# Last section's quantisation between its gates, down turns one tile ahead, first B loads before the barrier, decays before the first silu

## The edit

Four edits. (1) In the last section (b0 is None), DVE interleaves: two gate tiles, the scale of their quarter, the rounding of the quarter before. POOL divides quarter k + 1 before it finishes quarter k. A second scratch (`rounder`, in the attention's idle `pt`) lets a rounding start while the subtraction before the last is over. (2) There, PE issues `down_turn(i + 1)` before `down(i)`. (3) The first four B loads of a scan section are issued at the end of the section C before it, ahead of the barrier. For that `bs` lies over `xn1` and `tqx`, and two waits assure that these are done with. SP's wait for the stored head parts comes after the loads. (4) ACT computes the first two decays of a section M before the first silu. Everywhere else the instructions and their order are as before.

```diff
@@ SBUF layout: scan tiles
+            bs = [sb(f"bs{i}", [P, HALF], F32, sec) for i in range(RING)]
             sa = [sb(f"sa{i}", [P, HALF], F32, sec) for i in range(4)]
             hT = [sb(f"hT{i}", [P, 3, HALF], F32, sec) for i in range(2)]
-            bs = [sb(f"bs{i}", [P, HALF], F32, sec) for i in range(RING)]
@@ SBUF layout: tiles of C
             xn1 = sb("xn1", [P, TILES, P], F32, sec)
+            tqx = sb("tqx", [P, N], F32, sec)
             xnT1 = sb("xnT1", [P, TAPS - 1 + N], F32, sec)
             bc = sb("bc", [96, N], F32, sec)
             bch = [sb(f"bch{i}", [96, N], BF16, sec) for i in range(2)]
-            tqx = sb("tqx", [P, N], F32, sec)
@@ shared
+        def rounder(b0, k):
+
+            return tq[:, :] if b0 is not None or k % 2 == 0 else pt[0][:, :, :, :].rearrange("p h j q -> p (h j q)")[:, 0:2 * F]
@@ SP, C
                 if b1 is not None:
                     store_b(b1)
+                    sp.wait_ge(S["xnT1_p"], b1 * 2 + 2)
+                    settle(sp)
+                    sp.wait_ge(S["link1"], b1 * N_LINK1 + N_LINK1)
+                    settle(sp)
+                    for t in range(RING):
+                        load_b(b1, t)
+                if b0 is not None:
+                    sp.wait_ge(S["part_out"], b0 * 32 + 32)
+                    settle(sp)
@@ SP, heads_out
-                sp.wait_ge(S["part_out"], b0 * 32 + 32)
-                settle(sp)
@@ SP, M
-                if b1 is not None:
-                    for t in range(RING):
-                        load_b(b1, t)
@@ POOL, T: the loops over quarters become over(k) and back(k)
+                    pool.tensor_tensor(v, v, rounder(b0, k), ALU.subtract).then_inc(S["q_done"], 1)
...
+                if b0 is not None:
+                    for k in range(4):
+                        over(k)
+                    for k in range(4):
+                        back(k)
+                else:
+                    over(0)
+                    for k in range(4):
+                        if k < 3:
+                            over(k + 1)
+                        back(k)
@@ ACT, M
-                silu(0)
                 decay(0, 0)
                 decay(0, 1)
+                silu(0)
@@ PE, T
+                if b0 is None:
+                    first_pass(0)
+                    pe.wait_ge(S["hb_r"], nth("hb_r", b1 * TILES + TILES - 1))
+                    down_turn(0)
+                    for i in range(TILES):
+                        if i + 1 < TILES:
+                            down_turn(i + 1)
+                        down(i)
+                    return
@@ DVE, T: the bodies of the loops become gated(i), scale_of(k), round_off(k), result(i)
+                def round_off(k):
+                    f = b1 * 4 + k
+                    link, _ = chain("q_round", f * 3)
+                    dve.wait_ge(S["q_over"], f + 1)
+                    dve.wait_ge(S["q_done"], nth("q_done", 2 * (f - (1 if b0 is not None else 2))))
+                    rounding(dve, link, quarter(k), rounder(b0, k))
...
+                if b0 is None:
+                    for k in range(4):
+                        gated(2 * k)
+                        gated(2 * k + 1)
+                        scale_of(k)
+                        if k:
+                            round_off(k - 1)
+                    round_off(3)
+                    for i in range(TILES):
+                        result(i)
+                    return
```

More of the change, by code:

```diff
@@ L496, in each, with over, back @@
                     return v.unsqueeze(2).broadcast_to([P, 2 * F // BLK, BLK])
-                for k, v in enumerate(quarters):
+                def over(k):
+                    v = quarters[k]
                     pool.wait_ge(S["q_scale"], (b1 * 4 + k) * 3 + 3)
                     pool.tensor_tensor(blocks(v), blocks(v), each(rinv[:, k, :]), ALU.mult).then_inc(S["q_over"], 1)
-                for k, v in enumerate(quarters):
-                    f = b1 * 4 + k
+                def back(k):
+                    v, f = quarters[k], b1 * 4 + k
                     pool.wait_ge(S["q_round"], f * 3 + 3)
-                    pool.tensor_tensor(v, v, tq[:, :], ALU.subtract).then_inc(S["q_done"], 1)
+                    pool.tensor_tensor(v, v, rounder(b0, k), ALU.subtract).then_inc(S["q_done"], 1)
                     pool.wait_ge(S["q_done"], nth("q_done", 2 * f))
                     pool.tensor_tensor(blocks(v), blocks(v), each(amax[:, k, :]), ALU.mult).then_inc(S["q_done"], 1)
+                if b0 is not None:
[9 more added lines that the diff above has]
+                        back(k)
             sections(pool, M, T, C)
@@ L1377, in maxima, with gated @@
                                       negate=True).then_inc(S["max_r"], 1)
+                def gated(i):
+                    f = b1 * TILES + i
+                    dve.wait_ge(S["tg_r"], f + 1)
+                    dve.scalar_tensor_tensor(out=tg[i % 2][:, :], in0=tg[i % 2][:, :], scalar=1.0, in1=bank((6, 4)[i % 2])[:, 0:F],
+                                             op0=ALU.add, op1=ALU.mult).then_inc(S["tgg_r"], 1)
+                    dve.wait_ge(S["tgg_r"], nth("tgg_r", f))
+                    dve.wait_ge(S["gu_p"], nth("gu_p", f))
+                    dve.tensor_tensor(hb[:, i, :], tg[i % 2][:, :], bank(7)[:, 0:F], ALU.mult).then_inc(S["hb_r"], 1)
@@ new lines, in quarter, with scale_of @@
+                def quarter(k):
+                    return hb[:, 2 * k:2 * k + 2, :].rearrange("p i d -> p (i d)")
+                def scale_of(k):
+                    link, _ = chain("q_scale", (b1 * 4 + k) * 3)
+                    dve.wait_ge(S["hb_r"], nth("hb_r", b1 * TILES + 2 * k + 1))
+                    scales(dve, link, quarter(k), amax[:, k, :], rinv[:, k, :], 2e-12)
+                def round_off(k):
[4 more added lines that the diff above has]
+                    rounding(dve, link, quarter(k), rounder(b0, k))
@@ new lines, in result @@
+                def result(i):
+                    dve.wait_ge(S["dn_p"], nth("dn_p", b1 * TILES + i))
+                    dve.tensor_tensor(res[:, i, :], x1[:, i, :], bank(6 + i % 2)[:, 0:P], ALU.add).then_inc(S["res_r"], 1)
+                if b0 is None:
[9 more added lines that the diff above has]
+                    return
@@ L1379, in first_pass @@
                 def first_pass(s):
                     for i in range(TILES):
-                        f = None if b1 is None else b1 * TILES + i
                         maxima(s, i)
                         if b1 is not None and s == 0:
-                            dve.wait_ge(S["tg_r"], f + 1)
-                            dve.scalar_tensor_tensor(out=tg[i % 2][:, :], in0=tg[i % 2][:, :], scalar=1.0, in1=bank((6, 4)[i % 2])[:, 0:F],
-                                                     op0=ALU.add, op1=ALU.mult).then_inc(S["tgg_r"], 1)
-                            dve.wait_ge(S["tgg_r"], nth("tgg_r", f))
-                            dve.wait_ge(S["gu_p"], nth("gu_p", f))
-                            dve.tensor_tensor(hb[:, i, :], tg[i % 2][:, :], bank(7)[:, 0:F], ALU.mult).then_inc(S["hb_r"], 1)
+                            gated(i)
@@ L1390, in first_pass @@
                         if b1 is not None and s == 2:
-                            dve.wait_ge(S["dn_p"], nth("dn_p", f))
-                            dve.tensor_tensor(res[:, i, :], x1[:, i, :], bank(6 + i % 2)[:, 0:P], ALU.add).then_inc(S["res_r"], 1)
+                            result(i)
                 def split_max(s):
@@ L1409, in second_pass @@
                 def second_pass(s):
-                    if b0 is None and (b1 is None or s > 1):
-                        return
-                    quarters = [hb[:, 2 * k:2 * k + 2, :].rearrange("p i d -> p (i d)") for k in range(4)]
                     if b1 is not None and s == 0:
-                        for k, v in enumerate(quarters):
-                            link, _ = chain("q_scale", (b1 * 4 + k) * 3)
-                            dve.wait_ge(S["hb_r"], nth("hb_r", b1 * TILES + 2 * k + 1))
-                            scales(dve, link, v, amax[:, k, :], rinv[:, k, :], 2e-12)
+                        for k in range(4):
+                            scale_of(k)
                     for half in range(2):
@@ L1433, in second_pass @@
                         if b1 is not None and s < 2:
-                            f = b1 * 4 + 2 * s + half
-                            link, _ = chain("q_round", f * 3)
-                            dve.wait_ge(S["q_over"], f + 1)
-                            dve.wait_ge(S["q_done"], nth("q_done", 2 * (f - 1)))
-                            rounding(dve, link, quarters[2 * s + half], tq[:, :])
+                            round_off(2 * s + half)
                 for s in (0, 2):
```

## The program it belongs to

```python
xn = _layernorm(x)
x = x + banded_attention(xn, Wqkv, Wout) + experts(xn, wr, w1, w2)   # 16 heads, band of 64; 8 experts, top 2
xn = _layernorm(x)
x = x + state_space(xn, ...) + fp4_ffn(xn, w_gate, w_up, w_down)
...
# state_space: conv, silu, delta = clip(softplus(dt), 0.001, 0.1), then for 16 states
h = exp(delta * A) * h + delta * u * B_t ;  y += h * C_t
# fp4_ffn: every operand is quantised in blocks of 16, h too
h = silu(fp4(xn) @ fp4(w_gate).T) * (fp4(xn) @ fp4(w_up).T) ;  out = fp4(h) @ fp4(w_down).T
# fp4(v): scale = max|v| / 6 per block, v / scale rounded to the grid 0, .5, 1, 1.5, 2, 3, 4, 6, times scale
```

## The kernel as it stood

| | us |
|---|---|
| three runs, median | 1656.39 (1649.14 to 1658.58) |
| the profiled execution | 1667.77, span 1666.0 |
| busy in the span: PE, DVE, ACT, POOL | 1349.0, 1176.5, 763.7, 637.7 |
| mean granted TensorE clock | 0.926 |
| the chain that ended last | PE 49%, DVE 22%, issue 12%, ACT 6%, POOL 4%, DMA 4% |
| POOL's wait for bs loads, whole kernel | 216.9 in 7 waits |
| mean of one: up product half (L909), decay (L668), table load before a decay | 0.620, 0.689, 1.283 |
| B store to landing (median of 4) | 1.9 |

### Profiler output for the unedited kernel

One profiled execution on the slowest core, in us unless ns is written; L12 is line 12 of the kernel. 1 busy time (PEld: TensorE's weight loads), 2 busy tenths in 40 slices (PEclk: granted clock), 3 DMA queues, 4 the chain that ended last, 5 costly groups with the idle time before them and its releaser, 6 DMA issues.

```text
span 1666.0 us, 26271 instructions
## 1 busy us (share of the span) xinstructions
PE 1349.0 (81%) x8790; PEld 837.0 (50%) x8790; DVE 1176.5 (71%) x1993; ACT 763.7 (46%) x1161; POOL 637.7 (38%) x524
## 2 busy tenths in 40 slices
PE   4499987896988889988988789988988898845555
PEld 3256665643444567734544567634545676412224
DVE  2333456466999976559999765559999874479973
ACT  3322222547766242467755143567765244254321
POOL 4000000005989230008989040018988130056623
PEclk9699999999999999999999889999999999979985
DMA  6130003014111021013110021023110030022100
GB/s 157 52 56 1 0 16 59 3 40 114 57 46 45 14 38 40 2 63 114 54 45 27 17 43 33 2 76 103 54 49 20 3 58 17 0 77 70 57 0 13
DMA packets 54754, 72.27 MB, mean 43 GB/s; under 512 B 8293, under 2 KB 25597, under 8 KB 54565
## 3 DMA queue, kind: packets, MB, share of 16 engines
q1 hardware_dynamic: 49456, 68.40, 15.8%
q10 hardware_dynamic: 5156, 2.12, 0.5%
HBM read 61.36 MB, written 9.04 MB: 42 GB/s over the span
## 4 chain that ended last, share of the span: by engine, by line
PE 49%; DVE 22%; issue 12%; ACT 6%; POOL 4%; DMA 4%; SPq 2%; ACTq 1%; DVEq 1%; POOLq 0%
PE ps L909 9%; PE ps L922 5%; DVE xn L1312 5%; DVE hc L1324 3%; PE ps L803 3%; DVE negmax L1376 3%; PE ps L1066 3%; DMA ks<-parts_d 3%; PE ps L1082 3%; DVE x_in L1312 3%; PE ps L1068 3%; PE ps L980 3%; POOL y L458 2%; PE ps L981 2%; PE ps L944 2%
## 5 line engine op out<-in xcount | busy, mean ns | idle before, releaser
L468 POOL TENSOR_TENSOR dBu<-du,bs 128x512 f32<-128x512 f32 x256 | 326.7, 1281 | 254.9 <-DMA bs<-b_d 216.9
L909 PE MATMUL ps<-xnT,w1T 128*128 128x512 f32 (+1 forms) x768 | 384.8, 620 | 35.2 <-ACT sa L660 15.8
L668 ACT ACTIVATE ps<-delta,A_s 128x512 f32<-128x512 f32 x256 | 175.1, 689 | 180.3 <-DVE x_in L1312 120.1
L922 PEld LDWEIGHTS ps<-w2T,hT 128*128 128x128 f32 (+1 forms) x1536 | 199.9, 202 | 112.6 <-issue 67.0
L922 PE MATMUL ps<-w2T,hT 128*128 128x128 f32 (+1 forms) x1536 | 208.7, 289 | 37.6 <-DVE x L1297 36.0
L458 POOL TENSOR_TENSOR y<-y,hc 128x512 f32<-128x512 f32 x168 | 214.2, 1277 | 17.9 <-DVE hc L1324 17.3
L909 PEld LDWEIGHTS ps<-xnT,w1T 128*128 128x128 f32 (+1 forms) x768 | 130.7, 188 | 157.2 <-issue 113.9
L441 POOL COPY x<-x 128x1024 f32<-128x1024 f32 x4 | 4.1, 1036 | 500.0 <-DVEq L190 500.0
L1286 DVE TENSOR_TENSOR hT<-sa,ps 128x512 f32<-128x512 f32 (+1 forms) x192 | 130.5, 680 | 82.0 <-PE ps L909 60.4
L703 ACT ACTIVATE pt<-ps 128x1024 f32<-128x1024 f32 x128 | 130.0, 1022 | 115.3 <-PE ps L1068 115.3
L1376 DVE TENSOR_REDUCE negmax<-ps 128x4 f32<-128x1024 f32 x128 | 153.8, 1222 | 38.1 <-PE ps L981 37.0
(11 more groups left out here) (232 smaller groups left out, 2259.6 us busy)
## 6 DMA issues: line engine op xcount, KB each, us to landing
bs<-b_d SPq DMA_DIRECT2D x128, 256.0 KB, 3.3
qs<-parts_d SPq DMA_DIRECT2D x144, 64.0 KB
ks<-parts_d SPq DMA_DIRECT2D x144, 64.0 KB
parts_d<-part SPq DMA_DIRECT2D x8, 768.0 KB, 3.6
st<-in_L_ffn_w SPq DMA_DIRECT2D x16, 128.0 KB, 5.4
x_in<-in_L_attn_x SPq DMA_DIRECT2D x4, 512.0 KB, 4.7
out<-res SPq DMA_DIRECT2D x4, 512.0 KB, 3.3
st<-in_L_ffn_w SPq DMA_DIRECT2D x8, 176.0 KB, 5.8
```

Source lines behind the costliest of these rows:

```text
L468: pool.tensor_tensor(dBu[g][n_ % 2][:, :], du[:, g, tb * HALF:(tb + 1) * HALF], bs[n_ % RING][:, :], ALU.mult)\
L668: act.activation(decay_bank(g), delta[:, g, tb * HALF:(tb + 1) * HALF], ACT.Exp, scale=A_s[:, g, n_:n_ + 1]).then_inc(S["dA_r"], 1)
L909: pe.matmul(bank((2, 6)[k % 2] if gate else k % 2)[0:m, :], w1T[:, k // 3, gate * F + f0:gate * F + f0 + m], xnT[:, BAND + tb * HALF:BAND ...
L922: t = pe.matmul(bank(3)[:, s * P:(s + 1) * P], hT[e % 2][0:m, c, s * P:(s + 1) * P], w2T[0:m, e, c, :], start=(c == 0), stop=(c == 2))
```

## Timing with the edit

The edit saved 0.71% of the run time.

| | before | after |
|---|---|---|
| median of 16 runs each, us | 1657.13 | 1642.99 |
| lowest, highest, us | 1645.12, 1672.51 | 1635.14, 1653.75 |
| ratio after / before | | 0.9929, 95% interval 0.9906 to 0.9952 |
| profiled execution's span, us | 1666.0 | 1639.5 |
| mean granted TensorE clock | 0.926 | 0.933 |

The ratio of 0.9929 is 11.8 us of 1657, with an interval from 8.0 to 15.6. The kernel is faster, and its time lies in the range, but 20.8 us were forecast. The spans differ by 26.5 us, but the same kernel varies by 19 to 27 us between executions, so one span proves little. I therefore cut the profiles into sections, from one anchor to the next.

The account below looks back on a forecast made before the run. DVE was taken to bound the scan sections, a chain of waiting engines the last section. 14.4 us there plus 6.4 in the scan sections made 20.8, so 1656.4 would become 1635.6 us; range of 8 in 10: 1626 to 1648.

Parts of the forecast that it names:

- What bounds the kernel: DVE bounds the scan sections; in the last section a chain of engines waiting for each other sets the end.
- Quantisation beside the gates: Last section: interleaving gate tiles, scales and roundings on DVE makes the stretch to the fourth rounding's end 7.7 us shorter.
- The lock of the last rounding: Last section: the fourth rounding's third instruction, with two SBUF inputs, waits for POOL's instruction, at a price of 1 us.
- Turns ahead: Last section, PE: a tile takes 3.15 or 1.7 us, six tiles 12.5; last result 14.4 us sooner, quantisation's gain included.
- Rival C: Last section: PE stays at 1.2 GHz for the whole down pass; gain 7.5 + 6.4, time 1642.5 us; chance 0.11.
- Early loads, cover for the issue: End of section C: SP's issue of four B loads is hidden by 3.8 us before ACT's last gate activation ends.
- Last scan section: The scan section without experts: its first scan starts, and the section ends, 2.8 us sooner.
- First expert-and-scan section: 2.8 us shorter: 1.97 from the wait before the fourth up product, 0.9 from the fifth load.
- Second and third section: Second and third expert-and-scan sections: second scans move by 0.37 us each, so each section is 0.4 us shorter.
- the signs: First three scan sections: first scan 5 us sooner after the silu activations of C, second only 0.4 to 2.
- the scan sections' 6.4 us: Early B loads and decays first: 2.8 + 0.4 + 0.4 + 2.8 over four scan sections; bounds zero and 12.1.
- rival B: The scan sections return nothing; time 1642.0 us; chance 0.12.

Follow-up runs that it names:

- one_scratch: Changed kernel with one scratch instead of two for the last section's roundings, each waiting for the subtraction of the quarter before; a single time, 1645.17 us.
- two_early: Changed kernel with only the first two B loads early, the third and fourth behind the barrier ahead of the head transfers; ratio to before 0.9876.
- turn_only: Kernel before with one edit alone: in the last section TensorE turns a tile ahead of its down product; ratio to before 0.9907.
- mixed_pe: Changed kernel with fifth to eighth B loads each ahead of 9 head transfers, and the third up product behind the first spread of C; ratio to before 0.9891.
- scan_only: Kernel before with the two scan edits (early B loads, decays ahead of the first silu) and the old last section; ratio to before 1.0000.
- no_ahead: Changed kernel with turn and down product of a tile strictly in sequence in the last section, quantisation beside the gates kept; ratio to before 0.9915.

## Review

### Why the prediction was right or wrong, point by point

**What bounds the kernel: right.** The last section was a chain, and it gave nearly all of the gain.

**Quantisation beside the gates: right, 1 us too large.** Forecast: fourth rounding 34.6 us after the start, 7.7 less than before; measured 35.6, 6.7 less. A cycle of two gates, scale and rounding took 7.4, 8.0 and 7.4 us, forecast 7.2 each: the wait for an odd tile's up product was 0.59, 1.27 and 0.59 instead of 0.4. The 1.27 was at 1.2 GHz (granted clock 0.50 from 1606.53 to 1608.07), the 0.59 at the fast level. The bounds (29 to 36.4) held it.

**The lock of the last rounding: right.** Its third instruction took 1.96 us beside GpSimd's product of 1.55, and 0.89 where GpSimd was idle (one_scratch). The second took 1.89. The whole rounding took 4.4, forecast 4.3. The lock cost 1.07 us, forecast 1. The rule of the Trainium skill, SBUF — State Buffer, section "Who interferes with whom", that a VectorE instruction with two SBUF inputs and a GpSimd instruction that reads SBUF exclude each other, agrees with that row.

**Turns ahead: right, 2 us too small.** A tile at 1.2 GHz took 3.11 (forecast 3.15), at 2.4 GHz 1.44 (forecast 1.7: the turn of 0.33 was halved as said, but the first part of a product took 0.45, not 0.71, when the turn ran ahead of it). The clock rose in the second of the six tiles after the first result, a tile sooner than assumed. From the fourth rounding's end to the last result's: 10.7 us, forecast 12.8 (12.5 from the first result), 19.5 before. Two sums in this term don't come out of their own parts: two tiles of 3.15 and four of 1.7 are 13.1, not 12.5, and six tiles at 1.2 GHz would leave a gain of 8.0, not 7.5. The term as a whole: 15.6 against 14.4. It came so close partly by luck: its first half was 1.0 too large and its second 2.2 too small. Rival C fell.

**Early loads, cover for the issue: right.** In the first scan section SP had issued its four loads 5.2 us before ScalarE's last gate activation ended (3.8 forecast).

**Last scan section: right.** 2.8 forecast, 3.4 in the pair of profiles; over all kernels 129.5 with early loads (10 profiles) and 132.7 without (4), so 3.2. It comes from the loads alone.

**First expert-and-scan section: right sum, wrong reason.** I put 1.97 us on the fourth up product and 0.9 on the fifth load. In two_early the section took 173.1; in turn_only, which has the order of before, but a fifth load in time, 173.4. So all that the scan edits did there beside the load was worth some 0.3 us, and the fifth load's 5.28 us of waiting about 2.8. That the sum came out was luck.

**Second and third section: wrong.** -0.4 each was forecast, +3.8 and +2.0 came. The step that failed is the sentence "The 36 head transfers of the scan section start 3.6 us sooner, and so does the fifth load". I let the transfers take as long as before. From the first head transfer's issue to the product that waited for the fifth load it was 19.7 us before (746.39 to 766.06, with the four B loads on the way too) and 27.1 after (731.90 to 758.96, without them). Counted from the last gate activation, the fifth load was issued 2.7 us sooner (13.5 instead of 16.2), but its product started 5.0 us later (27.2 instead of 22.2), and the fifth state's first scan at 28.5 instead of 26.3 (760.26, and 770.22 in the earlier trace rows). The early scans had not made the load more urgent there: with it in time (two_early) that scan starts at 26.3 too. The margin was there to be read: in the first section the load was already late. With the load in time (two_early), the two sections came out at 173.9 and 173.5, 0.1 and 0.4 under those of before: without that step the forecast of 0.4 each would about have stood.

All 42 expert-and-scan sections of the 14 kernels show it. GpSimd's wait for the fifth load was at most 2 us in 27 of them; these took 172.8 to 174.1 us, but for one of 175.5. In the other 15 the wait was 2.8 to 10.2 us and the section 174.6 to 182.9. Sorted by ScalarE's order instead, the sections don't part: with the load in time both orders give 173 to 174.

**A step that I left out.** I said that silu 1 would meet TensorE where it was just free, and didn't see that the third up product waits for silu 0 (two banks). With the decays first that silu ended 1.8 us later (4.9 us after the last gate activation in the second section, 3.0 before). TensorE waited 0.8 to 1.2 us for it (in the second section its clock was at 0.50 until 740.40), and VectorE 4.45, 4.45 and 2.47 us at the first spread of C. The wait ahead of the fourth up product was gone, but that product didn't come sooner, and nor did the second state's scans: forecast 2.0, 0.4 and 0.4 us sooner, they came 1.3 and 1.7 us later and 0.8 sooner. The first scans came 3.8, 2.7 and 2.7 us sooner (the signs named 5), so all of their lead was lost there in two of the three sections. Repaired (mixed_pe, second scans 10.3 to 10.4 us after the last gate activation), it was worth 1.7 us in three sections. Why a section is 173 to 174 us long whether its second scans come at 10.3 or at 13.2 us isn't shown.

**Sum.** By sections -16.2 us, by the median -14.1, by the ratio -11.8; forecast -20.8. The term that was mis-sized is the scan sections' 6.4 us. They returned nearly nothing (0.6 by the two profiles, 1.0000 by scan_only), because the fifth load's delay in the second and third section took back what the first and last gave. That was rival B's number, and the median, 1642.99, lies nearer to rival B's 1642.0 than to the forecast of 1635.6; the mechanism is one that rival B didn't name.

### What to carry to other kernels

When a load moves ahead, look at the first one that does not: it keeps its place in the queue behind everything else. A queue's speed read from one stretch need not hold when what stands ahead of it changes, so leave a margin, or put the short transfer that someone waits for ahead of the long batch that nobody does. And where TensorE works in a loop of turn, copy, product, issue the next turn first: it takes a wait of 0.6 us out of each tile here, at either clock level.

### What the runs showed of the hardware that I had not expected

- Equal DMA transfers (36 of 64 KB from DRAM to SBUF, issued at the same pace) moved 88 to 133 GB/s where no 256 KB load was queued just ahead of the first, and 135 to 191 where two or four were, at nearly the same busy share (0.50 to 0.54). In the two stretches whose packets are counted above, each packet kept its engine busy twice as long at 93 GB/s as at 176. The cause is open.
- TensorE at 1.2 GHz in the down pass of the kernel before (granted clock 0.50 from 1631 to 1658), with a gap of 0.6 us in each tile; with the turns ahead alone its tiles took 1.44 us, those of the fast level, from the third tile after the first result. But in no_ahead, with the same gaps, the clock rose as well: from the second tile after the first result on they are at the fast level. There TensorE had idled 1.15 us ahead of the third product, where it was 3.95 before, and 0.69 us ahead of the first turn, where it was 14.5. So the gaps alone don't hold the clock down; what TensorE had done ahead of them differed.
- The first instruction of a rounding, where it started beside GpSimd's product, took 1.71 us (one_scratch), and 0.53 alone, though it has a single SBUF input.
